# Which engine issues the stores of the ternary weight pieces

**Profiler page.** One profiled execution on the slowest core, in us unless ns is written; L12 is line 12 of the kernel. 1 busy time (PEld: TensorE's weight loads), 2 busy tenths in 40 slices (PEclk: granted clock), 3 DMA queues, 4 the chain that ended last, 5 costly groups with the idle time before them and its releaser, 6 DMA issues. The chain is left out here.

```text
span 2337.5 us, 37843 instructions; the slowest of 8 cores (2325.5 to 2337.5 us)
## 1 busy us (share of the span) xinstructions
PE 2044.8 (87%) x11906; PEld 1042.6 (45%) x11906; DVE 1673.5 (72%) x2425; ACT 1288.4 (55%) x1887; POOL 459.2 (20%) x590
## 2 busy tenths in 40 slices
PE   0369999999999999887885269989999999999997
PEld 0135555455455455443442144434444444444554
DVE  0057777888888888777875357677877787787875
ACT  0247777666667667554543166556656565655541
POOL 0013323333332332323332200000000000000102
PEclk9889999999999999999997689999999999999998
DMA  9943554465455455454445310101221211111123
GB/s 164 153 118 122 150 158 151 131 176 147 144 161 153 143 159 157 122 151 126 118 139 159 124 47 15 46 12 46 47 53 46 55 45 46 46 37 36 37 55 72
DMA packets 94590, 237.61 MB, mean 102 GB/s; under 512 B 18089, under 2 KB 26537, under 8 KB 94139
## 3 DMA queue, kind: packets, MB, share of 16 engines
q1 hardware_dynamic: 69707, 176.46, 24.0%
q0 software_dynamic: 15472, 50.34, 13.5%
q10 hardware_dynamic: 9216, 8.39, 1.1%
HBM read 201.60 MB, written 50.34 MB: 108 GB/s over the span
## 5 line engine op out<-in xcount | busy, mean ns | idle before, releaser
L377 PE MATMUL PS<-WBIG,XT 128*128 128x512 bf16 x3072 | 737.1, 386 | 3.9 <-DMA WBIG<-wg 2.4
L1045 PE MATMUL PS<-XQF,WBIG 128*128 128x512 bf16 (+2 forms) x2304 | 494.0, 359 | 14.3 <-DVE A L1195 13.6
L1062 PE MATMUL PS<-WBIG 128*128 128x512 fp8e4 (+2 forms) x2112 | 495.4, 379 | 6.0 <-DVE WBIG L1201 6.0
L377 PEld LDWEIGHTS PS<-WBIG,XT 128*128 128x128 bf16 x3072 | 292.9, 99 | 308.9 <-issue 25.0
L1171 DVE SCALAR_TENSOR_TENSOR A<-PS,CW,A 128x510 f32<-128x510 f32 (+2 forms) x288 | 198.0, 687 | 192.6 <-ACT A L1104 192.4
L1045 PEld LDWEIGHTS PS<-XQF,WBIG 128*128 128x128 fp8e4 x2304 | 222.7, 98 | 244.4 <-issue 33.8
L1062 PEld LDWEIGHTS PS<-WBIG 128*128 128x128 bf16 (+2 forms) x2112 | 224.2, 107 | 234.7 <-issue 12.4
L1104 ACT ACTIVATE A<-PS,CB,CW 128x510 f32<-128x510 f32 (+2 forms) x288 | 209.2, 726 | 213.0 <-PE PS L1045 212.9
L463 PE MATMUL PS<-WBIG,OGT 128*128 128x512 bf16 x1024 | 244.9, 384 | 1.7 <-ACT OGT L583 1.4
L561 ACT ACTIVATE VT<-PS 128x512 bf16<-128x512 f32 x128 | 76.2, 595 | 250.1 <-DVE WT L754 209.0
L1195 DVE SCALAR_TENSOR_TENSOR A<-PS,CW,A 128x510 f32<-128x510 f32 (+2 forms) x288 | 198.5, 689 | 17.7 <-DVE A L1171 0.5
(11 more groups left out here) (120 smaller groups left out, 2679.8 us busy)
## 6 DMA issues: line engine op xcount, KB each, us to landing
WST<-w1t SPq DMA_DIRECT2D x64, 512.0 KB, 6.3
WST<-w2t SPq DMA_DIRECT2D x64, 512.0 KB, 5.4
XL<-x SPq DMA_DIRECT2D x32, 512.0 KB, 8.1
XS<-x POOLq DMA_DIRECT2D x32, 512.0 KB, 5.8
x1s<-XS SPq DMA_DIRECT2D x32, 512.0 KB, 4.7
FFO<-x1s POOLq DMA_DIRECT2D x24, 512.0 KB, 5.5
y<-FFO SPq DMA_DIRECT2D x24, 512.0 KB, 2.6
CTB<-cq SPq DMA_DIRECT2D x32, 256.0 KB, 3.3
```

Source lines behind the costliest of these rows:

```text
L377: mm = t.matmul(bank(n % 3), XT[:, (b % 2) * D + c * 128: (b % 2) * D + (c + 1) * 128], W[:, c * wm + off:c * wm + off + 512], start=(c == ...
L1045: mm = t.matmul(hbank(st)[:, 0:n2], W1F[:, c * 4096 + k * 128: c * 4096 + (k + 1) * 128], xqf(w, c, 0, n2), start=(c == 0), stop=(c == 7))
L1062: mm = t.matmul(obank(o)[0:m, hf * 512:(hf + 1) * 512], ych(w, c, 128 * j, 128 * j + m), W2F[:, c * 1024 + hf * 512: c * 1024 + (hf + 1) * ...
```

**Starting point.**

| | us |
|---|---|
| time, median of 3 runs | 2338.71 (2338.05 to 2338.89) |
| the profiled execution: time / span of its slowest core | 2339.1 / 2337.5 |
| spans of the 8 cores | 2325.5 to 2337.5 |
| TensorE busy | 2044.8 (87%) |
| VectorE busy | 1673.5 (72%) |
| ScalarE busy | 1288.4 (55%) |
| GpSimd busy | 459.2 (20%) |

**Reference program.**

```python
# x: (8, 4096, 1024); one layer: retention attention, then a ternary feed-forward
x = x + layernorm(attn(layernorm(x)))
x = x + layernorm(ffn(layernorm(x)))

def attn(x):                       # 16 heads, chunks with a running state S
    q, k, v, g = x @ Wq, x @ Wk, x @ Wv, x @ Wg
    q, k = rope(q, k)
    o = chunked_retention(q, k, v) # decay mask within a chunk, S between chunks
    return (rms(o) * silu(g)) @ Wo

def weight_quant(w):               # ternary weights: one scale for the whole matrix
    scale = 1.0 / clip(mean(abs(w)), 1e-05)
    return clip(round(w * scale), -1, 1) / scale

def ffn(x):                        # act_quant: 8-bit activations
    h = act_quant(x) @ weight_quant(w1).T
    h = silu(depthwise_conv1d(h, conv_w, conv_b))
    return act_quant(h) @ weight_quant(w2).T
```

**Modification.** ScalarE no longer waits for the ternary piece nor issues its store. SyncE does both, in four places of the turn after the loads and stores that it had; where a load needs the buffer of an earlier ternary step, that step's store is issued first.

```diff
+        stored = [0]
+
+        def store_to(n):
+            while stored[0] <= n:
+                kind, c = psteps[stored[0]]
+                if kind == "tern":
+                    s.wait_ge(v_tn, c + 1)
+                    s.dma_start(out=dwq[:, c * 512:(c + 1) * 512],
+                                in_=WT8[:].bitcast(BF16)).then_inc(d_w8, 16)
+                stored[0] += 1
+
+        def store_w(i, pos):
+            for n in prep_steps(i, pos):
+                store_to(n)
+
         def load_w(i, pos):
             for n in prep_steps(i, pos):
                 if n >= 3:
@@
                     if pk == "abs":
                         s.wait_ge(a_ab, pc + 1)
                     else:
+                        store_to(n - 3)
                         s.wait_ge(v_tn, pc + 1)
                 s.dma_start(out=wst(n), in_=wsrc(psteps[n][1])
                             ).then_inc(d_wl[n % 3], 16)
@@
                 s.wait_ge(d_acc, 16 * (i - 1))
                 s.dma_start(out=dx1[(i - 2) * 128:(i - 1) * 128, :],
                             in_=XS[:]).then_inc(d_st, 16)
+            store_w(i, 0)
             load_w(i, 2)
+            store_w(i, 1)
             if has(i + 2):
                 load_q(i + 2)
             load_w(i, 3)
+            store_w(i, 2)
             if has(i - 2):
                 s.wait_ge(v_xq, i - 1)
                 s.dma_start(out=dxq[(i - 2) * 128 + 1:(i - 1) * 128 + 1, :],
                             in_=XQ[:]).then_inc(d_sq, 16)
+            store_w(i, 3)
             if i == NB:
@@
                     s.wait_ge(d_wl[n % 3], 16 * (n // 3 + 1))
                     s.activation(wst(n), wst(n), AF.Abs,
                                  accum_out=WSUM[:, c:c + 1]).then_inc(a_ab, 1)
-                else:
-                    s.wait_ge(v_tn, c + 1)
-                    s.dma_start(out=dwq[:, c * 512:(c + 1) * 512],
-                                in_=WT8[:].bitcast(BF16)).then_inc(d_w8, 16)
```

**After the run.** The kernel now needs 2.3% less time.

| | before | after |
|---|---|---|
| time, median, us | 2338.38 | 2284.09 (2283.83 to 2287.25) |
| ratio, 95% interval | | 0.9771 (0.9754 to 0.9788) |
| spans of the 8 cores, us | 2325.5 to 2337.5 | 2267.6 to 2282.5 |
| span of core 3, us | 2337.5 | 2280.4 |

The account below looks back on a forecast made before the run. TensorE was taken to bound two-piece turns and VectorE to become the nearest limit in four-piece turns, once ScalarE's waits go; 15 + 48 = 63 us freed gives 2276 us, between 2262 and 2297.

Parts of the forecast that it names:

- Main cause: Attention part, ternary pieces: ScalarE idles in order before each store until VectorE finishes; 90.6 us before value evacuation, last eight turns.
- Turns with two pieces: 16 attention turns from about 422 us: TensorE busy 511 of 528 us, at most 17 us freed, 15 taken.
- Turns with four pieces: Last eight attention turns: 40 us each falls to 34, VectorE nearest limit at 30; 6 us each, 48 us freed.
- The window from 950 to 1270 us: Attention stretch of 320 us taken as eight four-piece turns, 40 us each; VectorE busy 238 us, 30 a turn.
- The turn of 40.5 us: One of the last eight attention turns, in which ScalarE idled once for 9.10 us ahead of the value evacuation.
- The rest of the turn's order stays: Attention turns: every store on SyncE stands where VectorE's next piece is still some operations away; no separate size given.
- Its rival: Attention turns: SyncE's weight fetch shifts about 4 us, 64 us lost over 16 turns, last eight gain nothing; 2403 us; slower 0.02.

**Why the prediction was right, and which term was too large.**

The forecast was 2276 us, within 2262 to 2297; measured were 2284.09 us against 2338.38 us, a gain of 54 us where 63 were forecast.

**Main cause, as predicted.** ScalarE works its queue in order, and at each piece it stood until VectorE had finished it, with the evacuations for TensorE behind that wait. The number that shows it: with SyncE issuing all stores and only the wait put back on ScalarE, the kernel took 2335.2 us, a ratio of 1.0004 to before, and in five turns with four pieces TensorE again waited 25.8 us for the squares of the output (24.4 before). With the stores left on ScalarE but a few operations later, it took 2272.6 us. So moving the wait past the moment at which it is fulfilled is the gain; the other engine is one way to do it.

**Turns with two pieces: right.** Forecast 15 us, found 17.6 us over 16 turns. TensorE was the limit there (busy 97% of the stretch), so the gain could be only its idle time; turns fell from 34.7 to 33.6 us, near the 33.4 us of the turns that make no piece. One caution: this stage is uneven after the change, 534.8 us on one core and 539.9 on another (554.8 to 555.1 before), while in both kernels in which nothing held the next loads back it took 534.9 us on every core.

**Turns with four pieces: the term that was mis-sized.** The prediction took the turn to fall from 40 to 34 us, 48 us in all, with VectorE as the nearest limit at 30 us of work. Over whole turns it was 42.5 us before and 38.1 us after, 4.4 us in place of 6, and this stage with the last turns gave 37.2 us in place of 48. Two errors:

- *VectorE's share.* The window from 950 to 1270 us, divided by 8, is not eight turns of 42.5 us, and it begins while a turn with two pieces still runs. Over five exact turns VectorE has 32.6 us of work, not 30. The turn of 40.5 us that seemed to confirm 40 was no whole turn: it ran from ScalarE's second evacuation of the transposed output (`OGT`) in one turn, at 1089.53 us, to the first one of the next, at 1129.99. The second one of the next starts at 1132.46, 42.9 us on.
- *The loop.* The work was set beside the turn as a plain limit, with little room for waits. But VectorE's statistics of the second layernorm go to GpSimd and then to ScalarE, which normalizes the output projection into `XS`. Behind that stand ScalarE's evacuation of the query and the load that adds `x` to `XS`, and VectorE waits for both: 8.7 + 10.2 us in five turns. Taking these statistics 3.3 us earlier in VectorE's order, with no work removed, made the turn 34.7 us and the time 2271.0 us. Halving VectorE's ternary work in these turns gave 34.4 us and 2259.07 us. In both, TensorE was busy for 97 to 98% of these turns, so the two gains can't be compared with each other: TensorE stops them at about the same length.

**"The rest of the turn's order stays": wrong, and worth some microseconds.** The prediction took it that the new place of the stores changes nothing else, and checked only that no store comes too late for the next piece. Its rival noted that SyncE would hold the next loads back by 4 us, but priced only ScalarE's wait for their data. The hold was there (4.0 us between two issues where it had been 0.4), and ScalarE hardly waited for the tiles (2.7 us over all 16 two-piece turns). What it cost was the DMA engines: the held-back loads of 3 x 512 KB now ran together with the load into `XS`, which landed after 8.4 us instead of 6.3. With the fourth store issued behind these loads, `XS` landed after 6.5 us, VectorE's wait on it fell from 10.2 to 2.9 us in five turns, and the kernel took 2268.7 us. The Trainium skill, "DMA: Bandwidth & Descriptors", section "Issuing engines are not separate DMA queues", says that transfers started by different engines run on the same 16 DMA engines and interleave. The runs agree: four-piece turns of 36.3 us with the stores issued by ScalarE and by SyncE alike, once the loads come early.

**What came along without being in the sum.** With shorter gaps of TensorE its granted clock in these turns was 0.96 instead of 0.94. Of the 22 us by which five turns got shorter for TensorE, 5.4 us are faster matmuls and the rest is less idle time; whether the turns, held by VectorE's loop, needed the faster matmuls isn't shown. With the gaps nearly gone (the statistics earlier) the clock was 1.00, and the matmuls took 168.69 us instead of 175.22.

The change and its version with the early loads lie about 15 us apart. The five four-piece turns give 1.8 us each on core 3, which would be about 14 us over eight turns, and the two-piece turns up to 5 us on the cores that were uneven. The direction is sure: the executions took 2283.8 to 2287.3 us with the change and, but for one of 2287.66, 2268.3 to 2270.0 with the early loads. Not settled is why held-back loads make the two-piece turns uneven on some cores only.

**What to carry to other kernels.**

An engine that works in order should issue a transfer of another engine's result only where that result is surely ready; otherwise everything behind it pays, and moving the issue a few operations later on the same engine does as well as moving it to another. When the wait goes to a queue that also issues loads, put it behind the loads that need nothing from it, and look at what those loads will meet on the DMA engines. To forecast a turn once a wait is gone, don't take the largest busy time alone: measure it over whole turns, then follow the loop that returns to the same engine and add the waits in it.

**What the hardware showed that was not expected.**

**GpSimd's tiny operations depend on what VectorE runs beside them.** The three operations on 128x1 that follow the statistics of the second layernorm take 0.63, 1.59 and 0.26 us in the changed kernel, where VectorE makes a ternary piece at that moment. With the statistics taken earlier, the same three run beside VectorE's reduction of `XS`:

```profile
1048.34 0.23 POOL L376 TENSOR_SCALAR SM<-SM 128x1 f32<-128x1 f32 x1 [9.10 <-DVE SM L863]
1048.72 0.57 POOL L379 TENSOR_TENSOR SM<-SM,NEGH 128x1 f32<-128x1 f32 x1
1049.46 0.26 POOL L382 TENSOR_SCALAR SM<-SM 128x1 f32<-128x1 f32 x1 [0.18 <-POOL SM L379]
```

That is 1.4 us less in a loop that sets the turn, so part of what the new order gained may be this and not the 3.3 us of place; the two were not separated. All five four-piece turns show it in both kernels, but for one first operation of 0.35 us. And within the execution with the earlier statistics, the same kinds of operation that follow the statistics of `XS` meet a ternary piece and take 0.62 to 0.64 and 1.59 us in four of five turns. Those of the first layernorm, in the same turn beside an idle VectorE, take 0.24 and 0.57 us. The Trainium skill, "SBUF — State Buffer", section "SBUF: two separate sides", says that VectorE and GpSimd share one pair of ports as an exclusive lock: a GpSimd operation, or a VectorE operation of certain kinds, holds the pair for its whole instruction once it has started. The trace agrees that what VectorE runs can lengthen GpSimd's operations, 1.59 us in place of 0.57; that a lock is the reason it doesn't show.

**A short gap on TensorE is mostly paid for twice.** After a gap of 2.77 us in the changed kernel the next projection took 2.61 us, where the same eight matmuls take 1.89 us:

```profile
1056.52 0.27 PE L436 MATMUL PS<-VT,ABM 128*128 128x128 bf16 x1 [2.77 <-ACT XS L627]
...
1057.76 2.61 PE L397 MATMUL PS<-WBIG,XT 128*128 128x512 bf16 x8
...
1060.87 1.89 PE L397 MATMUL PS<-WBIG,XT 128*128 128x512 bf16 x8
```

The granted clock around that gap, from the windows of the same kernel (stretch, length, TensorE matmul and weight load, VectorE, ScalarE, GpSimd, granted clock, DMA share, GB/s), is 0.84 and 0.85 of 2.4 GHz, a mix of the two levels 1.2 and 2.4 GHz, and 1.00 afterwards:

```profile
1051.00:1058.00 7.00, 4.23 (x31) 2.69 (x30) 5.09 (x9) 2.83 (x4) 3.42 (x4) 0.84 0.46 137
1058.00:1062.00 4.00, 4.00 (x24) 2.02 (x23) 3.73 (x8) 2.77 (x6) 0.00 (x0) 0.85 0.95 280
1062.00:1066.00 4.00, 4.00 (x32) 2.31 (x31) 1.72 (x4) 2.59 (x7) 1.07 (x3) 1.00 0.88 237
```

Cut finer, it is 1.00 from 1051 to 1054 us, 0.95 from 1054 to 1056, in the gap, 0.50 from 1056 to 1058, after the gap, 0.70 in the 2 us behind that and 1.00 from 1060 on. Of the five four-piece turns with such a gap four paid: gaps of 2.64, 2.77, 3.31 and 4.08 us were followed by a projection of 2.71, 2.61, 2.77 and 3.62 us. After a gap of 2.98 us it took 1.89 us, the full speed. So the length of the gap alone doesn't decide it, and these rows don't show what does.
